# A vision-transformer block: packed first chunks, and two token tiles embedded in three fp32r products

### Which function is being tuned?

```python
h = einsum('bnf,fh->bnh', patches(x), W)          # 16 images, 36 patches of 768, to 256
h = concatenate([cls_tok, h])                     # 16 x 37 = 592 tokens
h = h + attn(layernorm(h))
#   qkvu = x @ qkvu_w.T + b; q, k = lrpe(silu(q)), lrpe(silu(k))
#   out = (q @ k.T * mask) @ v; out = (u * srmsnorm(out)) @ out_w.T + out_b
h = h + ffn(layernorm(h))
#   weights quantised per row to int8, activations per tensor to uint8, 256 -> 1024 -> relu -> 256
```

### What does the change do?

The weights and the patches of tiles 0 and 1 lie packed in one array, `front`, so that each of the three chunks is one transfer. Tiles 0, 1 and 2 are still embedded in fp32. For tiles 3 and 4 the patches and the embedding weights are split into a high part in fp32r (ScalarE) and the rest (GpSimd and VectorE), and the embedding is high x high, high x low and low x high, 18 products a tile. The load of the Silu table, some normalisations and splits move in the order of ScalarE and VectorE. One filler product ahead of the embedding goes. Some tensors share memory: `u` lies in `xraw`, `y` in `act_qk`, `h2` in `h`.

```diff
+JOINT = 2
+FW = D + JOINT * P
+SPLIT = (3, 4)
...
@@ sync
             for c in range(W_CHUNKS):
-                cut = w_chunk(c)
-                sp.dma_start(wtok[:, cut, :], w_tok[:, cut, :]).then_inc(wtok_in[c], 16)
-                cut = slice(P * W_CUTS[c], P * W_CUTS[c + 1])
-                sp.dma_start(first_tiles(xraw)[:, :, cut], first_tiles(patches)[:, :, cut]).then_inc(x01_in[c], 16)
+                cut = slice(FW * W_CUTS[c], FW * W_CUTS[c + 1])
+                sp.dma_start(fr[:, cut], front[:, cut]).then_inc(front_in[c], 16)
...
@@ gpsimd
+            for c in range(W_CHUNKS - 1):
+                pool.wait_ge(w_hi_done, c + 1)
+                nc.gpsimd.tensor_tensor(wtok_split[1][:, w_chunk(c), :], wtok_chunk(c),
+                                        wtok_split[0][:, w_chunk(c), :].bitcast(F32), ALU.subtract).then_inc(w_lo_pool, 1)
...
+                if i == 0:
+                    pool.wait_ge(x_hi_done, 2)
+                    nc.gpsimd.tensor_tensor(x_split(1, SPLIT[1]), xraw[:, x_cols(SPLIT[1])],
+                                            x_split(0, SPLIT[1]).bitcast(F32), ALU.subtract).then_inc(x_lo_pool, 1)
...
@@ scalar
+            wtok_high(0)
             act.wait_ge(consts_set, CONSTS)
             act.wait_ge(first_in, 16)
-            for hd in range(H):
-                nc.scalar.activation(mask[0:PN, hd % 2, hd // 2, :], cst[0:PN, S_TRIL:S_TRIL + PN], ACT.Exp,
-                                     scale=cst[0:PN, S_SLOPE + hd:S_SLOPE + hd + 1]).then_inc(mask_exp, 1)
+            mask_exps(range(0, H // 2))
+            wtok_high(1)
+            mask_exps(range(H // 2, H))
...
+            wtok_high(2)
+            x_high(SPLIT[0])
+            x_high(SPLIT[1])
+            ln1_apply(0)
             nc.scalar.preload_act_table(ACT.Silu)
-            ln1_apply(0)
             ln1_apply(1)
+            wq_high(0)
             xT_high(0)
-            wq_high(0)
+            wq_high(1)
             ln1_apply(2)
             xT_high(1)
-            wq_high(1)
             xT_high(2)
             ln1_apply(3)
...
@@ vector
             ln1_stats(0)
             ln1_stats(1)
+            c = W_CHUNKS - 1
+            dve.wait_ge(w_hi_done, W_CHUNKS)
+            low(wtok_split[1][:, w_chunk(c), :], wtok_chunk(c), wtok_split[0][:, w_chunk(c), :]).then_inc(w_lo_dve, 1)
+            dve.wait_ge(x_hi_done, 1)
+            low(x_split(1, SPLIT[0]), xraw[:, x_cols(SPLIT[0])], x_split(0, SPLIT[0])).then_inc(x_lo_dve, 1)
             V.tensor_copy(ident_h[:, :], ident).then_inc(ident_done, 1)
             ln1_stats(2)
             xT_low(0)
             wq_low(0)
+            xT_low(1)
             ln1_stats(3)
-            xT_low(1)
             wq_low(2)
...
@@ tensor
+            def embed_split(i, parts):
+
+                for a, b in parts:
+                    if a:
+                        pe.wait_ge(*((x_lo_dve, x_lo_pool)[SPLIT.index(i)], 1))
+                    elif b:
+                        pe.wait_ge(w_lo_pool, W_CHUNKS - 1)
+                        pe.wait_ge(w_lo_dve, 1)
+                    else:
+                        pe.wait_ge(x_hi_done, SPLIT.index(i) + 1)
+                    x = x_split(a, i).rearrange("p (k t) -> p k t", k=KF)
+                    for k in range(KF):
+                        last = nc.tensor.matmul(ps[0:tok(i), acc_bank("tok", i), 0:D], x[:, k, :], wtok_split[b][:, k, :],
+                                                start=k == 0 and not a + b, stop=k == KF - 1 and a == 1)
...
-            keep_warm(B_TR, 5)
+            keep_warm(B_TR, 4)
...
             transpose_ln1(0)
-            pe.wait_ge(x_in[3], 16)
-            embed(3)
+            embed_split(3, ((0, 0), (0, 1), (1, 0)))
             transpose_ln1(1)
-            pe.wait_ge(x_in[4], 16)
-            embed(4, range(0, KF // 2))
+            embed_split(4, ((0, 0), (0, 1)))
             transpose_ln1(2)
-            embed(4, range(KF // 2, KF))
+            embed_split(4, ((1, 0),))
             pe.wait_ge(wq_hi_done, KD)
```

More of the change, by code:

```diff
@@ L97, in tok, with vit_block @@
     return min(P, T - P * i)
-def vit_block(nc, patches, w_tok, w_qkvu, w_out, w1, w2, early, row, out):
+def vit_block(nc, front, patches, w_qkvu, w_out, w1, w2, early, row, out):
     ctx = ExitStack()
@@ L122, in vit_block @@
         filler = sb("filler", [P, 512], BF16)
-        xraw = sb("xraw", [P, KF * T])
-        wtok = sb("wtok", [P, KF, D])
+        fr = sb("fr", [P, KF * FW])
+        xraw = sb("xraw", [P, KF * (T - JOINT * P)])
+        w_split = [sb(f"w_split{a}", [P, KF * (D + sum(tok(i) for i in SPLIT))], F32R) for a in range(2)]
         h = sb("h", [P, TT, D])
@@ L146, in vit_block @@
         v = sb("v", [P, 2 * PAIRS, D])
-        u = sb("u", [P, KD, T])
         em = sb("em", [P, 2, 2, NA, PN])
-        y = sb("y", [P, KD, T])
         sq = sb("sq", [P, KD, TP])
@@ L176, in vit_block @@
         rstd2 = sb("rstd2", [P, TT])
-        h2, xn2 = sb("h2", [P, TT, D]), xn
+        h2, xn2 = h, xn
         wT = wq[:, :, :].rearrange("p k f -> p (k f)").bitcast(F16)
@@ L181, in vit_block @@
         w2T = wT[:, KD * F:2 * KD * F].rearrange("p (t d) -> p t d", t=FT)
-        xh = xraw[:, 0:2 * KD * T].rearrange("p (s t) -> p s t", t=T)
+        xh = fr[:, 0:2 * KD * T].rearrange("p (s t) -> p s t", t=T)
         hT = rotT[:, :, :, :].rearrange("p a b t -> p (a b) t")
+        wtok_split = [t[:, 0:KF * D].rearrange("p (k d) -> p k d", k=KF) for t in w_split]
+        u = xraw[:, 0:KD * T].rearrange("p (k t) -> p k t", k=KD)
+        y = act_qk[:, :, :, :].rearrange("p x k t -> p (x k t)").rearrange("p (k t) -> p k t", k=KD)
         q1 = xh[:, 0:KD, :].bitcast(F16).rearrange("p k (t two) -> p k t two", two=2)[:, :, :, 0]
@@ L193, in vit_block @@
         x_in = [sem(f"x_in{i}") for i in range(TT)]
-        x01_in = [sem(f"x01_in{c}") for c in range(W_CHUNKS)]
-        wtok_in = [sem(f"wtok_in{c}") for c in range(W_CHUNKS)]
+        front_in = [sem(f"front_in{c}") for c in range(W_CHUNKS)]
+        w_hi_done, w_lo_pool, w_lo_dve = sem("w_hi_done"), sem("w_lo_pool"), sem("w_lo_dve")
+        x_hi_done, x_lo_dve, x_lo_pool = sem("x_hi_done"), sem("x_lo_dve"), sem("x_lo_pool")
         wq_in = [sem(f"wq_in{k}") for k in range(KD)]
@@ L289, in x_cols, with chunk_of, wtok_k, x_k @@
         def x_cols(i):
[L291 to L299, removed]
+            first = KF * P * (i - JOINT)
+            return slice(first, first + KF * tok(i))
+        def chunk_of(k):
+            c = max(c for c in range(W_CHUNKS) if W_CUTS[c] <= k)
+            return W_CUTS[c], W_CUTS[c + 1] - W_CUTS[c], k - W_CUTS[c]
+        def wtok_k(k):
+            k0, n, j = chunk_of(k)
+            return fr[:, FW * k0 + D * j:FW * k0 + D * (j + 1)]
+        def x_k(i, k):
+            if i >= JOINT:
+                return xraw[:, x_cols(i)].rearrange("p (k t) -> p k t", k=KF)[:, k, :]
+            k0, n, j = chunk_of(k)
+            first = FW * k0 + D * n + P * (n * i + j)
+            return fr[:, first:first + P]
+        def wtok_chunk(c):
+            first = FW * W_CUTS[c]
+            return fr[:, first:first + D * (W_CUTS[c + 1] - W_CUTS[c])].rearrange("p (k d) -> p k d", d=D)
+        def x_split(part, i):
+            first = KF * (D + sum(tok(s) for s in SPLIT[:SPLIT.index(i)]))
+            return w_split[part][:, first:first + KF * tok(i)]
         def quarter(qt):
@@ L482, in _, with wtok_high, x_high, mask_exps @@
             nc.scalar.preload_act_table(ACT.Exp)
+            def wtok_high(c):
+                act.wait_ge(front_in[c], 16)
+                high(wtok_split[0][:, w_chunk(c), :], wtok_chunk(c)).then_inc(w_hi_done, 1)
+            def x_high(i):
+                act.wait_ge(x_in[i], 16)
+                high(x_split(0, i), xraw[:, x_cols(i)]).then_inc(x_hi_done, 1)
+            def mask_exps(heads):
+                for hd in heads:
+                    nc.scalar.activation(mask[0:PN, hd % 2, hd // 2, :], cst[0:PN, S_TRIL:S_TRIL + PN], ACT.Exp,
+                                         scale=cst[0:PN, S_SLOPE + hd:S_SLOPE + hd + 1]).then_inc(mask_exp, 1)
+            wtok_high(0)
             act.wait_ge(consts_set, CONSTS)
             act.wait_ge(first_in, 16)
-            for hd in range(H):
-                nc.scalar.activation(mask[0:PN, hd % 2, hd // 2, :], cst[0:PN, S_TRIL:S_TRIL + PN], ACT.Exp,
-                                     scale=cst[0:PN, S_SLOPE + hd:S_SLOPE + hd + 1]).then_inc(mask_exp, 1)
+            mask_exps(range(0, H // 2))
+            wtok_high(1)
+            mask_exps(range(H // 2, H))
             act.wait_ge(ang_ready, 1)
@@ L953, in embed @@
                 for k in ks:
-                    last = nc.tensor.matmul(ps[0:n, acc_bank("tok", i), 0:D], x_tile(i)[:, k, :], wtok[:, k, :],
+                    last = nc.tensor.matmul(ps[0:n, acc_bank("tok", i), 0:D], x_k(i, k), wtok_k(k),
                                             start=k == 0, stop=k == KF - 1)
                 if ks[-1] == KF - 1:
```

(22 more changed lines are left out.)

### Where does the old version spend its time?

One profiled execution on the slowest core, in us unless ns is written; L12 is line 12 of the kernel. 1 busy time (PEld: TensorE's weight loads), 2 busy tenths in 40 slices (PEclk: granted clock), 3 DMA queues, 4 the chain that ended last, 5 costly groups with the idle time before them and its releaser, 6 DMA issues. The chain is left out here.

```text
span 81.4 us, 1726 instructions
## 1 busy us (share of the span) xinstructions
PE 70.0 (86%) x638; PEld 54.3 (67%) x638; DVE 55.0 (68%) x140; ACT 40.4 (50%) x70; POOL 29.8 (37%) x67
## 2 busy tenths in 40 slices
PE   3989999999898999984999999959994998949920
PEld 1337788887588999964889886738873464236700
DVE  0360039479756999587889469944699879969370
ACT  4599201658448036452224598172053639989200
POOL 6000424442750198997002780202325320217400
PEclk9999999999999999999999999999999999999999
DMA  0999999997000299286900000000000000000034
GB/s 18 219 325 373 409 376 378 383 432 316 8 8 0 54 229 263 59 180 165 233 26 0 0 8 0 0 0 8 0 0 0 0 12 0 0 0 0 0 133 165
DMA packets 5592, 9.72 MB, mean 119 GB/s; under 512 B 592, under 2 KB 4304, under 8 KB 5328
## 3 DMA queue, kind: packets, MB, share of 16 engines
q1 hardware_dynamic: 5440, 9.55, 36.5%
q10 hardware_dynamic: 144, 0.06, 0.3%
HBM read 6.58 MB, written 0.61 MB: 88 GB/s over the span
## 5 line engine op out<-in xcount | busy, mean ns | idle before, releaser
L954 PE MATMUL ps<-wtok,xraw 128*128 128x256 f32 (+1 forms) x60 | 16.8, 437 | 0.6 <-DMA xraw<-patches 0.5
L954 PEld LDWEIGHTS ps<-wtok,xraw 128*128 128x128 f32 (+1 forms) x60 | 12.5, 215 | 4.4 <-DMA wtok<-w_tok 2.1
L365 POOL TENSOR_TENSOR rstd<-veps,minus_half 128x1 f32<-128x1 f32 (+2 forms) x9 | 5.6, 622 | 11.3 <-DVE veps L648 6.9
L640 DVE SCALAR_TENSOR_TENSOR h<-small,ps 128x256 f32<-128x256 f32 (+1 forms) x5 | 2.4, 480 | 7.8 <-PE ps L954 7.8
L500 ACT ACTIVATE xn<-h,shift,rstd 128x256 f32<-128x256 f32 (+1 forms) x5 | 3.0, 600 | 7.9 <-POOL shift L377 7.9
L729 DVE TENSOR_TENSOR rot<-act_qk,trig 128x592 f32<-128x592 f32 x8 | 5.8, 763 | 1.6 <-ACT act_qk L519 1.6
L612 ACT ACTIVATE rotT<-ps,deq 128x592 f32<-128x592 f32 x8 | 6.0, 854 | 1.6 <-DVE hmx L887 1.6
L939 PE MATMUL ps<-filler 128*128 128x512 bf16 x18 | 5.6, 449 | 1.3 <-POOL filler L348 1.3
L744 DVE TENSOR_TENSOR em<-ps,mask 74x592 f32<-74x592 f32 x8 | 5.9, 764 | 0.8 <-PE ps L1003 0.8
L365 POOL TENSOR_TENSOR rrms<-rms,minus_half 128x1 f32<-128x1 f32 (+1 forms) x4 | 2.4, 588 | 11.2 <-DVE rms L759 11.2
L397 POOL TENSOR_SCALAR w1s<-w1s,winv 128x256 f32<-128x256 f32 x8 | 5.9, 749 | 0.4 <-DVE winv L705 0.4
(11 more groups left out here) (122 smaller groups left out, 149.5 us busy)
## 6 DMA issues: line engine op xcount, KB each, us to landing
rotT<-rot SPq DMA_DIRECT2D x8, 296.0 KB, 4.1
xraw<-patches SPq DMA_DIRECT2D x3, 384.0 KB, 6.1
wq<-w_qkvu SPq DMA_DIRECT2D x2, 512.0 KB, 7.5
w1s<-w SPq DMA_DIRECT2D x1, 1024.0 KB, 10.5
w2s<-w SPq DMA_DIRECT2D x1, 1024.0 KB, 12.6
out<-y SPq DMA_DIRECT2D x4, 148.0 KB, 1.9
wtok<-w_tok SPq DMA_DIRECT2D x1, 384.0 KB, 4.5
wtok<-w_tok SPq DMA_DIRECT2D x1, 256.0 KB, 3.8
```

Source lines behind the costliest of these rows:

```text
L365: return nc.gpsimd.tensor_tensor(dst, src, minus_half[0:n, 0:dst.shape[1]], ALU.pow)
L954: last = nc.tensor.matmul(ps[0:n, acc_bank("tok", i), 0:D], x_tile(i)[:, k, :], wtok[:, k, :], start=k == 0, stop=k == KF - 1)
```

### How long did it take before?

| what | value |
|---|---|
| time, median of 3 runs | 83.67 us (83.52 to 88.93) |
| the profiled execution | 83.41 us, span 81.4 us |
| TensorE matmul / weight load busy | 70.0 us (86%) / 54.3 us (67%) |
| VectorE, ScalarE, GpSimd busy | 55.0, 40.4, 29.8 us |
| embedding matmuls (line 954) | 60 passes, 16.8 us busy |
| one load of a ScalarE function table | 1.28 us; the one for Silu (line 503) at 7.36 us |
| first product of a projection (line 947) | 21.68 us |

### What was predicted before the run?

The prediction took TensorE to bound the stretch: 2.8 us won (1.2 packing, 1.6 split products) less 1.6 us lost to VectorE and ScalarE starts the projections about 1.2 us earlier, giving 82.4 us, between 81.1 and 83.7.

### Faster or slower?

Slower: a run takes 5.2% more time than it did.

The changed kernel takes 90.48 us (median of 4 runs, 87.40 to 92.75) against 83.59 us before: a ratio of 1.052 with a 95% interval of 1.038 to 1.066, slower by over 2%. The ratio is smaller than 90.48 over 83.59 because it compares only the runs within 1.5% of the fastest of their kernel (here 87.40 and 88.37 us). The mean granted clock of the four runs was 0.906, 0.906, 0.938 and 0.980, and the two longest runs are those at 0.906. The profiled execution is one of these two (92.60 us, span 90.4 us), so what it shows of the clock is the long case.

A forecast was written before the change was run, and what follows sets the result against it.

The forecast's parts named there:

- TensorE sets the pace: In the stretch the change acts on, TensorE embeds tokens almost without a pause from 6.23 us, so it sets the time.
- 1.6 us for replacing 12 fp32 passes by 18 fp32r products: Embedding of tiles 3 and 4: a tile costs 1.9 us instead of 2.75, together 1.6 us of TensorE time.
- The loss on VectorE and ScalarE: Ahead of the projections: low parts on VectorE, waiting statistics and the moved Silu table load lose 1.6 us.
- The low part of the last weight chunk: One of two VectorE subtractions of 768 columns, put at some 1.0 us each, with tile 2's statistics waiting behind both.
- the Silu load: Silu table load of 1.28 us, which moves from an idle stretch to between two normalisations.
- VectorE's side of this order: Remark that tile 3's statistics now also stand behind a low part on VectorE; no size given.
- VectorE's idle time of before: VectorE is idle only 1.8 us between 14 and 20 us, little room for the two subtractions.
- The packing: One packed transfer per chunk at the start: no wait for the second chunk and an earlier clock rise, 1.2 us in all.
- a wait of 0.48 us for the second chunk: TensorE's last wait for patches early in the token embedding, 0.48 us, expected to go because the second chunk lands sooner.
- the slow level of the clock: Only six TensorE passes between 8 and 10 us, against 11 or 12 later, read as a slow clock.
- The other side: Second chunk no earlier, clock rises late, subtractions, table load and statistics decide: projections 0.7 us later, kernel 84.3 us.

### Why was the prediction wrong?

It forecast 82.4 us and a projection that starts 1.2 us earlier; the kernel took 90.48 us, and 87.77 us when timed again, and the projection started 2.6 us later.

**The main cause.** The chain that decides after the change is not TensorE's. It runs from the statistics on VectorE over the inverse root on GpSimd and the normalisation on ScalarE to the transpose. From the first statistics to the first projection it took 10.14 us before and 13.27 us after. Two parts of the change make it longer: the new order of ScalarE and VectorE, and the five subtractions that make the low parts. With the order put back it took 11.94 us, with the subtractions left out 12.12 us, with both 10.23 us, and the time was then 82.53 us, level with the kernel before (ratio 1.000, 0.992 to 1.008). So the subtractions alone add 1.7 us, the order alone 1.9 us, and both together 3.0 us. With the packed chunks alone the chain took 10.13 us, and the kernel 82.33 us. The idle time that the longer chain leaves on TensorE is followed by a lower granted clock, which makes the loss larger.

**"TensorE sets the pace": the first step that failed.** The prediction read from a TensorE that was busy nearly all the time until 20 us that time saved there is gained. It counted 1.6 us for replacing 12 fp32 passes by 18 fp32r products in tiles 3 and 4 (its own figures, 2.75 us less 1.9 for each of two tiles, give 1.7). The term was too large by itself: from the first product of tile 3 to the next transpose the split takes 2.23 us, in the run with the old order and without subtractions (15.29 to 17.52), and the fp32 passes before took 2.59 (15.35 to 17.94), so a tile gains 0.36 us and not 0.85, since a product takes 124 ns and not the 105 read off a count of instructions in a window (the products of the value projection, from which it was read, start about 117 ns apart: 16 from 25.92 to 27.80 us before). And even this reached nothing: without subtractions and with the old order the chain was 10.23 us with 18 products, 10.13 with fp32.

**The loss on VectorE and ScalarE was seen, but mis-sized.** The prediction put it at 1.6 us, without a working, and set TensorE's 1.6 us against it, so that the chain should have kept its length; it became 3.1 us longer. Three things were missed:

- The low part of the last weight chunk took 1.79 us instead of 1.0, with a subtraction on GpSimd (13.29 to 14.49 us) running over its start; a low part of the same 768 columns right behind it took 0.94. No run takes that GpSimd subtraction away alone, but the same trace has the pair once more: the low part of 512 columns of the projection weights took 0.68 us at 18.59, and 1.05 at 23.73, where a GpSimd subtraction of 1.27 us had started 0.76 us earlier. In turn GpSimd's inverse root for tile 1, one value per partition, took 1.28 us under it and 0.56 in the run without subtractions. So tile 1's normalisation started at 16.40 us, after 1.13 us of waiting on GpSimd, though the Silu load, which the prediction had blamed, was over at 15.27. The Trainium skill, page "SBUF — State Buffer", section "Who interferes with whom", says that a VectorE instruction with two SBUF inputs contends with a GpSimd instruction that reads SBUF, that the ports they share are an exclusive lock, and that the order of issue decides who waits. These durations agree: the one that started first took its usual time, the later one was the long one.
- Tile 3's statistics stand behind tile 1's low part, which waits for ScalarE, where each high part of the projection weights (1.05 us) now stands ahead of a high part of the tokens. Tile 3 was embedded at 17.2 us and its statistics started at 20.30. The prediction mentioned VectorE's side of this order in half a sentence and gave it no time.
- VectorE's idle time of before, 1.8 us between 14 and 20 us, was mostly waits for TensorE's tiles (1.10 us ahead of tile 2's statistics, 0.46 ahead of tile 3's). The two subtractions took 2.73 us in front of tile 2's statistics, which started at 16.24 us, 1.5 us after tile 2 was embedded; before, they started at 15.40, when it was.

**The clock behind the gap was left out.** The prediction used the clock only for the start. After TensorE had been busy for 1.20 us of the 2 us from 18 to 20 and had then stood idle for 3.09 us, the granted clock was 0.53 from 24 to 30 us (the lower of its two levels, 1.2 GHz, for most of it): 27 matrix instructions, where a run with 13 fillers in the idle stretch and nearly the same start had a granted clock of 1.00 and did 48. In that trace of the change, of 92.60 us, it fell again near 43 us and stood at 0.52 from 44 to 54 us; in a second trace of the same kernel, of 87.09 us, it was 0.76 from 24 to 30 us and didn't fall again. The Trainium skill, page "TensorE: Matmul & The Clock Gate", section "What's actually happening", says that the array is throttled by default and that activity releases it; the lower clock behind the gap, and the 1.00 where fillers closed it, agree.

**What each part cost.** The spans of the profiled executions can be divided at the first projection. Up to it the two traces of the change take 2.6 us longer than the kernel before. From it to the end the kernel before took 59.7 us (81.4 less 21.68), the runs with the packed chunks alone and with the old order and no subtractions 59.8 and 59.5 us, all with the clock up. The change took 66.2 us in the run of 92.60 us (90.4 less 24.24) and 60.6 us in that of 87.09 us (84.9 less 24.30). So the late start is 2.6 us of the loss in both, and what follows it, where only the clock is known to differ, 6.4 and 0.9 us. The runs with fillers that kept a mean clock of 1.00 took 85.55 and 86.14 us, against 87.09 to 88.26 us in the three shorter of the change's four runs when timed again.

**The packing.** It was to bring the chain forward by 1.2 us: a wait of 0.48 us for the second chunk should go, and TensorE's passes should speed up earlier. The first product started later, at 4.28 us against 3.70, behind one transfer of 256 KB where two of 128 KB had been. Behind it the second chunk was there in time, and the 0.48 us were gone, as forecast. But the passes didn't speed up earlier for it: with the packed chunks alone TensorE did 10 passes from 8 to 10 us, and the first statistics started at 10.31 us; with the old order and no subtractions it did 7 and they started at 11.55, much as before (6 passes, 11.54), and the wait was gone in both. After the change they started at 10.97, and among the six other traces with packed chunks between 10.15 and 11.55. The prediction read the slow passes before 10 us as the slow level of the clock; the granted clock beside them is 1.00 before and after, so the rows don't show that, and what makes them slow stays open. A gain from the packing isn't settled either: alone it took 82.33 us against 83.69, but the fastest runs of the kernel before on that chip took 82.07 and 82.16. Over all timings 11 of 14 runs with the packed chunks and the chain at its old length took less than 82.7 us, and 4 of 24 of the kernel before, so the short runs may be more frequent with it.

**The other side.** The way named for a slower kernel was this chain, at 84.3 us and a projection 0.7 us later, and tied to a second chunk that lands no earlier. The chain held without that condition; the projection came 2.6 us later, and the step from a late chain to an idle TensorE and a slow clock was not taken.

### What carries over to other kernels?

A busy engine isn't the one that decides: before counting a saving on it, follow the next tile's chain through all engines, and ask what the work that the saving needs is put in front of. Splitting an operand moves work from TensorE to VectorE and GpSimd, and where two subtractions of SBUF operands overlapped on these two, the later one became longer by most of the overlap (1.79 us instead of 0.94). Where a change leaves TensorE idle, look at the granted clock behind the gap; a run with fillers in the gap helps to tell the late start and the slow clock apart.

### What did the runs show of the hardware?

The granted clock fell in idle stretches of 3.09, 3.04 and 1.69 us ahead of tile 3's transpose (the change, the run without subtractions, the run with the order put back); in these TensorE had also been busy for only 1.20, 0.92 and 1.14 us of the 2 us from 18 to 20. With the old order and no subtractions it stayed up behind 1.38 us of idling, and TensorE had been busy all through those 2 us. How long it then stayed at the lower level differed between two runs of the same kernel with nearly the same gap (3.09 and 3.04 us): 0.53 against 0.76 as the mean from 24 to 30 us. Later, TensorE did nothing from 41 to 42 us in the first and from 40 to 41 us in the second; the clock fell again only in the first. These two runs took 92.60 and 87.09 us.

VectorE and GpSimd made each other wait. A subtraction of 768 columns on VectorE took 1.79 us where one on GpSimd had started 0.23 us before it, and 0.94 us right behind; an inverse root of one value per partition on GpSimd took 1.28 us under a VectorE subtraction and 0.56 us without one.
